# The second normalisation moved into the last 52 steps, and the merges of halves given to TensorE

## The edit

In the second normalisation the work on node tile t is placed behind the earliest step after which no sum can reach it: VectorE, in each of the last steps, also mixes one tile, takes the statistics of another, and every seventh step forms the small factors of a chunk. ScalarE scales the sums by the reciprocal counts. TensorE adds the table's halves by two matmuls with the identity per tile, 14 a chunk, into the two PSUM tensors that the picks used; GpSimd has no part in it any more. The last group makes no one-hots for a group behind it. What is left after the last step is the last seven tiles. In the first normalisation TensorE, not GpSimd, merges the two sets of sums, by the same kind of matmul; the reciprocals of all node tiles are formed at once; VectorE adds chunk 0 to x and GpSimd the other six. The turning of the source indices on TensorE moves ahead of the last group of sums.

```diff
 # GpSimd, first normalisation
-                merge(0)
-                merge(1)
-                for c in range(CHUNKS):
-                    if c + 2 < CHUNKS:
-                        merge(c + 2)
-                    if c % 2 == 1:
-                        pool.wait_ge(fin_w[0], c + 1)
-                        pool.tensor_tensor(x_sb[:, chunk(c), :], x_sb[:, chunk(c), :], work[:, 1], ALU.add).then_inc(fin_x[0], 1)
+                for c in range(1, CHUNKS):
+                    pool.wait_ge(fin_w[0], c + 1)
+                    pool.tensor_tensor(x_sb[:, chunk(c), :], x_sb[:, chunk(c), :], work[:, c % 2], ALU.add).then_inc(fin_x[0], 1)
 # GpSimd, second normalisation: the merges of halves and the scaling go
-            pool.wait_ge(pick_used, SHARED * NT)
-            for c in range(CHUNKS):
-                pool.tensor_tensor(x_sb[:, chunk(c), :], x1_parts[:, chunk(c), 0, :], x1_parts[:, chunk(c), 1, :], ALU.add) \
-                    .then_inc(fin_merged[1], 1)
...
 # TensorE, first normalisation
+            pe.wait_ge(added, NS)
+            pe.wait_ge(src_turned, len(turn_banks))
+            for c in range(CHUNKS):
+                if c >= 2:
+                    pe.wait_ge(fin_w[0], c - 1)
+                for i in range(CT):
+                    for e in range(2):
+                        mm = pe.matmul(merged[c % 2][:, i * C:i * C + C], ident[:, :], acc[:, c * CT + i, e, 0:C], start=(e == 0), stop=(e == 1))
+                mm.then_inc(fin_merged[0], 1)
 # TensorE, round 1
                     share(G, j)
+                    for c in range(CHUNKS):
+                        if isinstance(G[0], int) and number(G) * J + j == merge_after(c):
+                            merge_x1(c)
+            def merge_after(c):
+                if c < 2:
+                    return 2 * SHARED * J + 2 * c
+                return (LAST + (c - 1) * CT + CT + 3) // B
+            def merge_x1(c):
+                if c < 2:
+                    pe.wait_ge(share_rows, SHARED)
+                else:
+                    pe.wait_ge(fin_x[1], (c - 1) * CT)
+                for i in range(CT):
+                    for h in range(2):
+                        mm = pe.matmul(merged[c % 2][:, i * C:i * C + C], ident[:, :], x1_parts[:, c * CT + i, h, :], start=(h == 0), stop=(h == 1))
+                mm.then_inc(fin_merged[1], 1)
 # ScalarE
+            def share_sums(c):
+                act.wait_ge(fin_small[1], 5 * (c + 1))
+                for t in range(c * CT, c * CT + CT):
+                    act.activation(acc1[:, t, 0:C], acc1[:, t, 0:C], ACT.Copy, scale=f_share[:, t:t + 1]).then_inc(fin_w[1], 1)
 # VectorE
+            def mix_x1(t):
+                c, i = t // CT, t % CT
+                if i == 0:
+                    dve.wait_ge(fin_merged[1], c + 1)
+                    dve.wait_ge(fin_small[1], 5 * (c + 1))
+                dve.wait_ge(fin_w[1], t + 1)
+                dve.scalar_tensor_tensor(out=x_sb[:, t, :], in0=merged[c % 2][:, i * C:i * C + C], scalar=f_keep[:, t:t + 1],
+                                         in1=acc1[:, t, 0:C], op0=ALU.mult, op1=ALU.add).then_inc(fin_x[1], 1)
+            def final_tile(t):
+                c, i = t // CT, t % CT
+                if c >= 1:
+                    mix_x1(t - CT)
+                    if i >= 1:
+                        statistics1(t - CT - 1)
+                if c >= 2 and i == 1:
+                    factors(1, c - 2)
+                if i == CT - 1:
+                    if c >= 1:
+                        statistics1(t - CT)
+                        variances1(c - 1)
+                    scales1(c)
             def final1():
-                scales1()
-                for c in range(CHUNKS):
-                    mix_x1(c)
-                    statistics(1, c)
-                    if c >= 1:
-                        factors(1, c - 1)
+                factors(1, CHUNKS - 2)
+                for t in range(NT - CT, NT):
+                    mix_x1(t)
+                    statistics1(t)
+                variances1(CHUNKS - 1)
                 factors(1, CHUNKS - 1)
 # VectorE, in each step of round 1
                         add1(G, j * B + i)
-                        flag1(near(G, 1), j * B + i)
+                        if not ending:
+                            flag1(near(G, 1), j * B + i)
+                        if isinstance(G[0], int) and 0 <= number(G) * K + j * B + i - LAST < NT:
+                            final_tile(number(G) * K + j * B + i - LAST)
```

More of the change, by code:

```diff
@@ L74, in graph_kernel @@
     LEAD = NT // B + 1
+    LAST = ET - 1
     assert FULL_LAPS % 2 == 0
@@ L196, in graph_kernel @@
         work = rows[:, :, :].rearrange("p k w -> p (k w)")[:, 0:2 * CT * C].rearrange("p (b t c) -> p b t c", b=2, t=CT)
-        fin = rows[:, :, :].rearrange("p k w -> p (k w)")[:, 2 * CT * C:2 * CT * C + 6 * NT].rearrange("p (i t) -> p i t", i=6)
+        f_top, f_part = scan_a[:, 0:NT], scan_a[:, NT:2 * NT]
+        f_inverse, f_keep = scan_b[:, 0:NT], scan_b[:, NT:2 * NT]
+        f_share = below[:, 0:NT]
         psU = [ps("psU0", (P, B, 256)), ps("psU1", (P, B, 256))]
@@ L209, in graph_kernel @@
         turn_banks = quarters[0:3] + [xT_bank]
+        merged = [u[:, :, :].rearrange("p k w -> p (k w)") for u in psU]
         consts, memsets, fills, fills2 = sems("consts memsets fills fills2")
@@ L236, in graph_kernel @@
         msg_ready, sums_ps, added = sems("msg_ready sums_ps added")
-        raw_zero, raw_in, raw_turn, turned_ps, src_turned, place_made, fin_even = sems(
-            "raw_zero raw_in raw_turn turned_ps src_turned place_made fin_even")
+        raw_zero, raw_in, raw_turn, turned_ps, src_turned, place_made, fin_first = sems(
+            "raw_zero raw_in raw_turn turned_ps src_turned place_made fin_first")
         idx1_ready, local1_ready, S1_ready, sums1_ps, added1, iota_ps = sems(
@@ L499, in _ @@
                     .then_inc(table_in[m % TR], 16)
-            def merge(c):
-                pool.tensor_tensor(acc[:, chunk(c), 0, 0:C], acc[:, chunk(c), 0, 0:C], acc[:, chunk(c), 1, 0:C], ALU.add) \
-                    .then_inc(fin_merged[0], 1)
             def final0():
-                merge(0)
-                merge(1)
-                for c in range(CHUNKS):
-                    if c + 2 < CHUNKS:
-                        merge(c + 2)
-                    if c % 2 == 1:
-                        pool.wait_ge(fin_w[0], c + 1)
-                        pool.tensor_tensor(x_sb[:, chunk(c), :], x_sb[:, chunk(c), :], work[:, 1], ALU.add).then_inc(fin_x[0], 1)
+                for c in range(1, CHUNKS):
+                    pool.wait_ge(fin_w[0], c + 1)
+                    pool.tensor_tensor(x_sb[:, chunk(c), :], x_sb[:, chunk(c), :], work[:, c % 2], ALU.add).then_inc(fin_x[0], 1)
             pool.wait_ge(hi_out, 16 * BLOCKS)
@@ L744, in _ @@
             weave(last_group(2), spreads=False, chain=False)
-            weave(last_group(3), spreads=False, chain=False, middle=False)
             pe.wait_ge(raw_turn, 1)
@@ L752, in _ @@
             tr.then_inc(turned_ps, 1)
+            weave(last_group(3), spreads=False, chain=False, middle=False)
+            pe.wait_ge(added, NS)
[7 more added lines that the diff above has]
+                mm.then_inc(fin_merged[0], 1)
             place_of = [0] * K
@@ L962, in weave1, with root1, normalize1 @@
                         take_shared(G)
+            def share_sums(c):
+                act.wait_ge(fin_small[1], 5 * (c + 1))
+                for t in range(c * CT, c * CT + CT):
+                    act.activation(acc1[:, t, 0:C], acc1[:, t, 0:C], ACT.Copy, scale=f_share[:, t:t + 1]).then_inc(fin_w[1], 1)
+            def root1(c):
+                act.wait_ge(fin_var[1], c + 1)
+                act.activation(rstd[:, c % 2, 0, :], mv[:, c % 2, :, 1], ACT.Sqrt, bias=eps_col[:, :]).then_inc(fin_std[1], 1)
+            def normalize1(c):
+                act.wait_ge(fin_rs[1], c + 1)
+                for i in range(CT):
+                    xt = x_sb[:, c * CT + i, :]
+                    act.activation(xt, xt, ACT.Identity, bias=rstd[:, c % 2, 2, i:i + 1],
+                                   scale=rstd[:, c % 2, 1, i:i + 1]).then_inc(fin_done[1], 1)
             for rnd in range(2):
@@ L972, in _ @@
                     groups1(act, weave1)
+                    for c in range(CHUNKS):
+                        if c >= 1:
+                            root1(c - 1)
+                        share_sums(c)
+                        if c >= 1:
+                            normalize1(c - 1)
+                    root1(CHUNKS - 1)
+                    normalize1(CHUNKS - 1)
+                    continue
                 for c in range(CHUNKS + 1):
@@ L1303, in _, with scales0 @@
             weave(last_group(3), spreads=False, chain=False, middle=False)
-            def scales0(part, n):
+            def scales0():
                 v = fin_small[0]
-                den = acc[:, part, :, C:WX]
```

(89 more changed lines are left out.)

## What the kernel has to compute

```python
# round 0
e = leaky_relu(x[src] @ w1 + x[dst] @ w2, 0.3) * a
logits = e.reshape(-1, 8, 16).sum(-1)
attn = softmax of logits over the edges with the same dst
x = layernorm(x + segment_sum((x[src] @ w1) * attn, dst))
# round 1
enhanced = segment_sum(x[src] * edge_weight, dst) / max(segment_sum(edge_weight, dst), 1e-8)
mask = counts > 1e-8
x = layernorm(x * (1 - 0.3 * mask) + enhanced * (0.3 * mask))
```

## Where the time went without the edit

| | us |
|---|---|
| median of 3 runs | 4120.07 (4117.74 to 4120.76) |
| profiled execution, its own time | 4116.66 |
| span of its profile | 4114.9 |
| TensorE busy | 3386.4 (82%) |
| VectorE busy | 3344.9 (81%) |
| ScalarE busy | 2818.9 (69%) |
| GpSimd busy | 3050.5 (74%) |

### Its profile

One profiled execution on the slowest core, in us unless ns is written; L12 is line 12 of the kernel. 1 busy time (PEld: TensorE's weight loads), 2 busy tenths in 40 slices (PEclk: granted clock), 3 DMA queues, 4 the chain that ended last, 5 costly groups with the idle time before them and its releaser, 6 DMA issues. The chain is left out here.

```text
span 4114.9 us, 115055 instructions
## 1 busy us (share of the span) xinstructions
PE 3386.4 (82%) x24310; PEld 3078.9 (75%) x24311; DVE 3344.9 (81%) x11630; ACT 2818.9 (69%) x5830; POOL 3050.5 (74%) x3131
## 2 busy tenths in 40 slices
PE   6877777777777777778773999999999999999983
PEld 5766666666666666666663998998899899898882
DVE  5888877887787787878878888888888888888887
ACT  4655555555555555555554998999899899888872
POOL 6777777777777777777764777777777777777775
PEclk8999999999999999999995999999999999999995
DMA  7322222222222222222221222222222222222222
GB/s 159 67 60 60 60 60 60 60 59 59 59 60 60 60 59 60 59 60 59 60 62 47 61 59 57 59 59 60 59 59 60 57 60 60 59 60 59 59 55 56
DMA packets 224590, 253.42 MB, mean 62 GB/s; under 512 B 100945, under 2 KB 173650, under 8 KB 224258
## 3 DMA queue, kind: packets, MB, share of 16 engines
q0 software_dynamic: 99264, 211.16, 21.4%
q1 hardware_dynamic: 124994, 39.31, 4.1%
HBM read 238.61 MB, written 14.02 MB: 61 GB/s over the span
## 5 line engine op out<-in xcount | busy, mean ns | idle before, releaser
L539 POOL DMA_INDIRECT rows<-hi_rows,idx_g x1664 | 1585.2, 953 | 507.2 <-issue 490.8
L539 POOL DMA_INDIRECT rows<-x_rows,idx_g x1412 | 1381.5, 978 | 444.3 <-issue 414.5
L803 PE MATMUL psU<-x_parts,picks 128*128 128x256 f32 x9800 | 1257.0, 283 | 73.3 <-DVE picks L1442 58.6
L803 PEld LDWEIGHTS psU<-x_parts,picks 128*128 128x128 f32 x9800 | 1182.2, 189 | 77.9 <-issue 58.8
L951 ACT ACTIVATE picks<-picks,one_col 128x512 fp32r<-128x512 f32 x1200 | 773.8, 708 | 0.0
L657 PE MATMUL psU<-rows,ident 128*128 128x272 f32 x1664 | 493.7, 420 | 307.3 <-DMA rows<-hi_rows,idx_g 261.6
L1448 DVE TENSOR_SCALAR S<-psC,neg_local_g,weight_g 128x128 f32<-128x128 f32 x1680 | 677.0, 404 | 1.4 <-PE psP L784 0.9
L1469 DVE TENSOR_TENSOR hj<-hj,psP 128x129 f32 x1664 | 472.3, 284 | 247.7 <-PE psP L784 213.0
L784 PE MATMUL psP<-rows,S 128*128 x3328 | 567.9, 306 | 116.7 <-SPq L448 60.2
L710 PE MATMUL psP<-rows,S 128*128 128x136 f32 x3328 | 531.0, 297 | 136.6 <-DVE acc L1225 120.2
L784 PEld LDWEIGHTS psP<-rows,S 128*128 128x128 f32 x3328 | 471.2, 195 | 192.7 <-issue 164.2
(11 more groups left out here) (175 smaller groups left out, 3332.9 us busy)
## 6 DMA issues: line engine op xcount, KB each, us to landing
rows<-hi_rows,idx_g POOLq DMA_INDIRECT x1664
rows<-x_rows,idx_g POOLq DMA_INDIRECT x1412
starts<-starts_flat SPq DMA_DIRECT2D x832, 8.0 KB
starts<-starts_flat SPq DMA_DIRECT2D x832, 0.1 KB
ST<-edge_rows SPq DMA_DIRECT2D x50, 256.0 KB
through<-through_flat SPq DMA_DIRECT2D x208, 0.5 KB
hi_rows<-rows SPq DMA_DIRECT2D x12, 272.0 KB, 4.0
x_rows<-x_sb SPq DMA_DIRECT2D x7, 448.0 KB, 3.0
```

Of the source, the lines that this page charges most:

```text
L539: pool.indirect_dma_start(rows[:, slot(G) + k, 0:width], None, table, bass.IndirectOffsetOnAxis(ap=idx_g[:, slot(G) // K if rnd == 0 else ...
L803: mm = pe.matmul(U[:, e, :], picks[:, t % OHS, e * P:e * P + P], x1_parts_r[:, t, :, :].rearrange("p h c -> p (h c)"), start=(t == 0 and e ...
```

## Expected

VectorE, not the gather, was to bound the last steps: 42 at 1.5 us, less 6, plus 5 (4026 to 4088), then 14 us, ending near 4103, about 12 us earlier; little change between rounds. Expected 4109 us, between 4092 and 4125.

## On the chip

Change in run time: -0.73%.

The changed kernel takes 4089.72 us (4087.04 to 4093.07) against 4120.41 us (4117.74 to 4121.49) beside it: ratio 0.9927, 95% interval 0.9913 to 0.9942, so 30.7 us by the medians.

A forecast was written before the change was run, and what follows sets the result against it.

The forecast's parts named there:

- The end: After the last step: putting the second normalisation under the steps ends the kernel near 4103, about 12 us earlier.
- The tail: Behind the last step: seven tiles, a last normalisation and the store remain, 14 us in all.
- The stretch from the first mix to the last sum: Last steps: some 42 steps at 1.5 us, less 6 for one-hots, plus about 5 for stalls, about 4026 to 4088.
- stalls: In the last steps: VectorE waits about 5 us behind TensorE's merges.
- VectorE's step: In the last steps: 0.60 us busy as before, 0.60 a tile, 0.3 for small operations and waits, about 1.5 us.
- little changes: Between the rounds: the stage ends within some 3 us of before.
- TensorE's merge of a chunk: Between the rounds: 14 matmuls a chunk take 4.6 us at the full clock or 7.3 at the half one.
- The clock: Rival, both places: TensorE stays at half clock, seven merges take 51 us between rounds, about 4129 us; slower had 0.07.
- the chunk's 4.7 us of before: Between the rounds: a chunk takes roughly 4.7 us now, its floor being ScalarE's 2.8 us with what follows.
- the 5.1 us operation: Start of the second normalisation before the change: counted in the 48.2 us standing alone on the path after the last step.

## Review

### Why the prediction was half right: the mechanism at the end, and a stage taken for unchanged

The forecast was 4109 us (4092 to 4125), 11 us faster; measured were 4089.72 us, 30.7 faster.

**The end: right in its mechanism, short by 5 us.** The forecast said that the normalisation would go under the last steps, that VectorE and not the gather would then set the pace, and that seven tiles, a normalisation and the store would stay. So it was: from the last gather to the end it took 40.7 us instead of 57.7, and with the same operations placed behind the last step instead of under the steps 55.4, so 14.7 of the 16.9 us are overlap. The tail was forecast as 14 us and measured 13.4.

The stretch from the first mix to the last sum was forecast as 62 us, 57 of VectorE's work and 5 of stalls, and took 60.5 (4017.4 to 4077.9), but that is luck: two terms erred against each other. VectorE's step was put at 1.5 us; unstalled it measured 0.97 us with the one-hot and 0.65 in the last group, where none is made. The forecast charged 0.60 us for mixing, statistics and factors plus 0.3 for small operations and waits to every step; 0.46 is what mixing and statistics take in a step, and the rest comes once in seven steps. So VectorE was busy 47.7 us only. Its waits were larger: 9.7 us for TensorE, 7.6 of them behind merges of a chunk, which took 3.3 to 5.7 us there, at a mean granted clock of 0.73 in that stretch. The last sum moved 18 us away from the last gather, not 22, because the stretch was 1.5 us shorter and began 2 us earlier ahead of the last gather's end.

**Between the rounds: the step that failed.** The forecast said that little changes there and that the stage ends within some 3 us of before; it became 12.5 us shorter. "Little changes" rested on two numbers. The first was TensorE's merge of a chunk at 4.6 or 7.3 us, worked out from groups of eight records that took 1.33 and 2.08 us; in one unbroken row of 196 records it was 3.16 us, 22.15 us for seven. The clock was no risk there: TensorE came out of the last sums at full clock (granted 1.00 from 2188 on) and, busy without a gap, stayed there. The second was the chunk's 4.7 us of before, with ScalarE's 2.8 us and what follows as its floor: that floor was 3.87 us, and the forecast did not ask what lay between, nor what lay ahead of the first chunk. From ScalarE's first chunk to its seventh it took 23.0 us instead of 26.5, and the first began 9.0 us sooner in the stage. With the first normalisation alone changed, the kernel took 4106.73 us instead of 4120.3.

**What the forecast did not see is that GpSimd held VectorE up.** The trace of before showed it: one and the same scaling on VectorE at 1.09 and 2.36 us, one product of seven numbers at 0.17 and 1.81 us, the long ones while GpSimd was adding. With only the merges put back on GpSimd the stretch between the rounds grew from 42.4 to 49.6 us, and the kernel took 4097.63 us: so 7.2 of the 12.5 us come from taking the merges off GpSimd. (The kernel before makes four merges in a row at the start of the stage, with the merges put back there are three, so the share may be larger.) Two things are in those 7.2: VectorE's waits (the clamp of the softmax denominators 2.12 us for 0.37, the first scaling of the sums 2.23 for 1.09), and GpSimd's own 5.0 us a chunk, itself stretched by VectorE (a merge of 3.03 us instead of 2.07). The trace shows them interlocked, and no run parts them. The Trainium skill, "SBUF — State Buffer", section "Who interferes with whom", says that an instruction of VectorE with two inputs in SBUF contends with a GpSimd instruction that reads SBUF, that tensor_scalar can contend too, when its operands let it run in a mode with two ports, and that the loser blocks until the other is through. The traces agree: the product of seven numbers ended with GpSimd's addition, and with GpSimd kept busy for nothing the clamp, a tensor_scalar, took 1.72 us instead of 0.37, while the scaling that has one input in PSUM stayed at 1.09. The same stood at the end of the kernel before, where the forecast counted it as work: the 5.1 us operation that opened its second normalisation, a clamp of 49 counts, ended with GpSimd's seven merges of halves, and with those off GpSimd, and seven counts at a time, the clamp took 0.14 to 0.33 us.

**The other 5.3 us of that stretch** are what remains with the merges on GpSimd: one pass of reciprocals in the place of two, three additions of about 1.06 us moved off VectorE, and the turning of the source indices moved ahead. All of it lies ahead of ScalarE's first chunk, which began 22.1 us into the stage in the kernel before and 16.9 with the merges back on GpSimd. Which of these gave how much was not tried apart.

**The main cause, then:** 14 us from the first normalisation, over half of its stretch by freeing GpSimd of the merges, and 15 us from the second, nearly all of it by overlap; each was measured alone, and together they make 28.5 of the 30.7 us.

### What to carry to other kernels

Before a stage is booked as unchanged, look in its timeline for the same operation at two durations, and at what the other engines did during the long one: a neighbour that seems to work for free may be the stage's cost. A tail of 48 us that waits for the last step is worth dealing out under the steps even where the engine that takes it becomes their bound, since what counts is that engine's idle time there. And price work that comes once in seven steps once in seven steps.

### What the runs showed of the hardware that was not expected

A VectorE operation of seven numbers a partition, 0.17 us alone, took up to 1.90 us with the merges back on GpSimd: it ended together with GpSimd's addition, so what it cost was what was left of that. GpSimd pays as well, 3.03 us there for a merge that took 2.07 in the kernel before. VectorE's reciprocals (2.60 us for 392 numbers) were the same under three additions of GpSimd as without them. A matmul with the identity on 128x128 fp32 took 0.23 us at full clock (22.15 us for 98), so TensorE merged a chunk in 3.16 us, slower than GpSimd's 2.07 us undisturbed, and the stage was still faster.
